# Decoder layer on one core: attention values turned to token order by masked copies and products, and a reordered tail

## What was changed

- An item's values stay on the chip. ScalarE copies `vn` four times into `vsel`, each time scaled by a column of 0 and 1 (`row_of`) that keeps the rows of one token of four; sixteen products of 64 x 64 by 64 x 128 (`wo8`, the output weight repeated by rows) add up to the projected values in token order. `o_scr`, `vtm`, `valT` and their transfers go.
- The loop's later parts come one step earlier (item s-3 instead of s-4, and so on), and VectorE's order in a step is values, sums of exponentials, residual sum, router.
- The tail's powers come for sets of 2, 3, 3, 3, 2 and 2 tiles, each ahead of the last store of the set before; every tile has a buffer of its own (`y3` in the space of `nB`).
- One Gelu on a single column runs after the last Exp.
- `wo8` (128 x 1024 floats) is loaded behind `mk`.

```diff
+SETS = ((0, 2), (2, 5), (5, 8), (8, 11), (11, 13), (13, 15))
...
+    row_of = (np.arange(P)[:, None] // CH % TOK == np.arange(TOK)[None, :]).astype(np.float32)
...
 SyncE
+                    sp.dma_start(wo8[:, :, :], a["wo8"]).then_inc(sem("mk_in"), 16)
...
-                    need(sp, "valT_tr", d - 2)
-                    need(sp, "o_stored", d, 32, 32)
-                    sp.dma_start(vtm[:, par, :], o_scr[bass.ds(d * P * C, P * C)].rearrange("(t c) -> t c", c=C)).then_inc(slot_sem("vtm_in", par), 16)
...
-                    need(sp, "vn_done", e, 2, 2)
-                    for u in range(2):
-                        dst = o_scr[bass.ds((e * 2 + u) * SEQ * C, SEQ * C)].rearrange("(h r k d) -> (r k) h d", h=H, r=TOK, d=DK)
-                        sp.dma_start(dst, vn[u * SEQ:(u + 1) * SEQ, :, :].rearrange("p g (w d) -> p (g w) d", d=DK)).then_inc(sem("o_stored"), 16)
...
 GpSimd
-                b, d, q = s - 1, s - 4, s - 6
+                b, d, q = s - 1, s - 3, s - 5
...
-            for k in range((TILES + 1) // 2 + 1):
-                if 2 * k < TILES:
-                    pair_rstd(k)
-                if k:
-                    for t in range(2 * k - 2, min(2 * k, TILES)):
-                        tile_store(t)
+            set_rstd(0)
+            for k, (lo, hi) in enumerate(SETS):
+                for t in range(lo, hi):
+                    if t == hi - 1 and k + 1 < len(SETS):
+                        set_rstd(k + 1)
+                    tile_store(t)
...
 TensorE
-                b, c, d = s - 1, s - 2, s - 4
-                r, q6 = s - 5, s - 6
+                b, c, d = s - 1, s - 2, s - 3
+                r, q5 = s - 4, s - 5
...
-                    need_slot(pe, "vtm_in", d, par)
-                    need(pe, "y2_done", d - 1)
-                    pe.transpose(ps[:, 0, 0:P], vtm[:, par, :], ident[:, :]).then_inc(sem("valT_tr"), 1)
...
-                    need(pe, "valT_ev", d)
-                    pe.matmul(ps[:, 0, P:2 * P], valT[:, :], xwT[:, 3, :], start=True, stop=True).then_inc(sem("wo_done"), 1)
...
+                    need(pe, "vsel_done", d)
+                    need(pe, "y2_done", d - 1)
+                    for k in range(DK):
+                        for u in range(2):
+                            half_p = slice(u * SEQ, (u + 1) * SEQ)
+                            mm = pe.matmul(ps[half_p, 0, P:2 * P], vsel[half_p, d % 2, k, :, :].rearrange("p h r -> p (h r)"), wo8[half_p, k, :],
+                                           start=(k == 0), stop=(k == DK - 1))
+                    mm.then_inc(sem("wo_done"), 1)
...
 ScalarE
+                    need(act, "vn_done", d, 2, 2)
+                    need(act, "wo_done", d - 2)
+                    for k in range(TOK):
+                        mm = act.activation(vsel[:, d % 2, :, :, k].rearrange("p d h -> p h d"), vn[:, :, :].rearrange("p g (w d) -> p (g w) d", d=DK),
+                                            ACT.Identity, scale=route[:, ROW_OF + k:ROW_OF + k + 1])
+                    mm.then_inc(sem("vsel_done"), 1)
...
-                if live(d):
-                    need(act, "valT_tr", d)
-                    act.activation(valT[:, :], ps[:, 0, 0:P], ACT.Copy).then_inc(sem("valT_ev"), 1)
...
+            act.wait_ge(sem("lsum_done"), ITEMS)
+            act.activation(gt[:, 0, 0:1], nhalf[:, :], ACT.Gelu).then_inc(sem("gelu_ready"), 1)
...
 VectorE, phase_bc (y2_sum holds the residual sum and the moments)
-                if live(d):
-                    need(dve, "x1o_done", d)
-                    need(dve, "y2c_done", d - 1)
-                    need(dve, "wo_done", d)
-                    dve.tensor_tensor(y2[:, :], ps[:, 0, P:2 * P], x1[:, at(d), :].rearrange("p o c -> p (o c)"), ALU.add).then_inc(sem("y2_done"), 1)
-                    moments(1, "ln2", d, y2[:, :])
                 if live(c):
                     values(c)
+                if live(b):
+                    sums(b)
+                if live(d):
+                    y2_sum(d)
...
-                if live(b):
-                    sums(b)
...
+            normed = 0
+            for t in range(TILES):
+                tile_sum(t)
+                if t > SETS[normed][1] - 1:
+                    for k in range(*SETS[normed]):
+                        tile_norm(k)
+                    normed += 1
+            for k in range(SETS[normed][0], TILES):
+                tile_norm(k)
...
+        "wo8": np.tile(np.asarray(inputs["L0_xattn_wo_w"]).T.reshape(CH, DK, C), (2 * TOK, 1, 1)),
```

More of the change, by code:

```diff
@@ L45 @@
 QK_SIZE = 2 * PAIRS * P * P
+ROW_OF = 2 * E + 1 + P
 WARM_UP = 10
 FILLERS = 8
+SETS = ((0, 2), (2, 5), (5, 8), (8, 11), (11, 13), (13, 15))
+SET_OF = [k for k, (lo, hi) in enumerate(SETS) for _ in range(lo, hi)]
 R_SPLIT = ((0, 1), (1, 4), (4, 8))
@@ L104, in const_tables @@
     part[np.arange(3 * E), E + np.repeat(np.arange(3), E)] = 1.0
-    return {"c_slot": slot, "c_route": np.concatenate([prio, base, run, tri], axis=1), "c_part": part, "c_fill": fill, "c_ids": ids,
+    return {"c_slot": slot, "c_route": np.concatenate([prio, base, run, tri, row_of], axis=1), "c_part": part, "c_fill": fill, "c_ids": ids,
             "c_left": left, "c_right": right.reshape(R0, H * SEQ)}
@@ L113, in build @@
     v_scr = nc.dram_tensor("v_scr", [ITEMS * P * C], FP32, kind="Internal").ap()
-    o_scr = nc.dram_tensor("o_scr", [ITEMS * P * C], FP32, kind="Internal").ap()
     bkt = nc.dram_tensor("bkt", [E * CAP, ROW], FP32, kind="Internal").ap()
@@ L145, in build @@
         br = sb("br", [BIAS_ROWS, 2, H * SEQ], BF16)
-        xwT = sb("xwT", [C, 4, C])
+        xwT = sb("xwT", [C, 3, C])
+        wo8 = sb("wo8", [P, DK, C])
         qb = sb("qb", [C, 1])
@@ L167, in build @@
         exp_g = sb("exp_g", [3 * E, OVER], BF16)
-        route = sb("route", [P, 2 * E + 1 + P])
+        route = sb("route", [P, 2 * E + 1 + P + TOK])
         slot = sb("slot", [SLOTS, SLOT_W])
@@ L212, in build @@
         vn = sb("vn", [P, HP, 2 * DK])
-        vtm = sb("vtm", [P, 2, C])
-        valT = sb("valT", [C, P])
+        vsel = sb("vsel", [P, 2, DK, H, TOK])
         y2 = sb("y2", [P, C])
@@ L243, in build @@
         gtT = sb("gtT", [P, 2, F])
[L244 to L248, removed]
+        st3 = sb("st3", [P, TILES, 6])
+        mv3 = sb("mv3", [P, TILES, 2])
+        ve3 = sb("ve3", [P, TILES])
+        rs3 = sb("rs3", [P, TILES])
         land = gT[0:RUNS, :, :].rearrange("p h c -> p (h c)")[:, 0:RUN * ROW]
         yo = zs[:, 0:TILES, :]
+        y3 = nB[:, :, :].rearrange("p s (t c) -> p (s t) c", c=C)[:, 0:TILES, :]
         ps = ctx.enter_context(nc.psum_tensor("ps", [P, 8, 512], FP32))
@@ L405, in phase_b @@
             def phase_b(s, par):
-                b, e, d = s - 1, s - 3, s - 4
-                if live(d):
-                    need(sp, "valT_tr", d - 2)
-                    need(sp, "o_stored", d, 32, 32)
-                    sp.dma_start(vtm[:, par, :], o_scr[bass.ds(d * P * C, P * C)].rearrange("(t c) -> t c", c=C)).then_inc(slot_sem("vtm_in", par), 16)
+                b = s - 1
                 if live(b):
@@ L419, in phase_b @@
                         sp.dma_start(dst[:, w], src[w]).then_inc(slot_sem("vbd_in", 1 - par), 16)
-                if live(e):
-                    need(sp, "vn_done", e, 2, 2)
-                    for u in range(2):
-                        dst = o_scr[bass.ds((e * 2 + u) * SEQ * C, SEQ * C)].rearrange("(h r k d) -> (r k) h d", h=H, r=TOK, d=DK)
-                        sp.dma_start(dst, vn[u * SEQ:(u + 1) * SEQ, :, :].rearrange("p g (w d) -> p (g w) d", d=DK)).then_inc(sem("o_stored"), 16)
             load_qk(0, 0)
@@ L443, in _ @@
             sp.dma_start(land, xt[0:RUNS, 0:RUN, :].rearrange("p r c -> p (r c)")).then_inc(sem("land_in"), 16)
-            for s in range(5, ITEMS + 4):
+            for s in range(5, ITEMS + 1):
                 load_qk(s, s % 2)
@@ L537, in _, with set_rstd @@
             pool.tensor_tensor(wg_r[:, :], wg_m[:, :], nhalf[:, 0:1].to_broadcast([P, E]), ALU.pow).then_inc(sem("wgr_done"), 1)
-            for s in range(4, ITEMS + 6):
+            for s in range(4, ITEMS + 5):
                 phase_b(s, s % 2)
[L541 to L544, removed]
+            def set_rstd(k):
+                lo, hi = SETS[k]
+                pool.wait_ge(sem("ln3_dve"), 3 * hi)
+                pool.tensor_tensor(rs3[:, lo:hi], ve3[:, lo:hi], nhalf[:, 0:1].to_broadcast([P, hi - lo]), ALU.pow).then_inc(sem("ln3_rstd"), 1)
             def tile_store(t):
@@ L753, in phase_bc @@
                             mm.then_inc(sem("SB_done"), 1)
[L754 to L760, removed]
-                if live(d):
-                    need_slot(pe, "vtm_in", d, par)
-                    need(pe, "y2_done", d - 1)
-                    pe.transpose(ps[:, 0, 0:P], vtm[:, par, :], ident[:, :]).then_inc(sem("valT_tr"), 1)
+                if live(q5):
+                    need(pe, "oh_done", q5)
+                    need(pe, "pos_done", q5 - 1)
```

(71 more changed lines are left out.)

## The computation

```python
# cross-attention; 16 heads of DK = 8. The split is a plain reshape, not a transpose
Q = (q @ wq_w.T + wq_b).reshape(b, H, 64, DK)      # K and V in the same way
attn = softmax(scores + attn_mask) * attn_mask1
val = einsum('bhqk,bhkd->bhqd', attn, V).reshape(b, 64, 128)
x = layernorm(x + val @ wo_w.T + wo_b)
# experts: one of 8 per token
h = gelu(x @ W1[idx] + b1[idx]);  o = (h @ W2[idx] + b2[idx]) * score
x = layernorm(x + o)
```

## Where the time went without the edit

| | before |
|---|---|
| median of 3 runs | 275.28 us (274.89 to 278.27) |
| the profiled execution's own time / its span | 277.6 us / 275.4 us |
| mean granted TensorE clock | 0.847 |
| PE / PEld busy | 226.0 us (82%) / 162.4 us (59%) |
| DVE / ACT / POOL busy | 166.8 / 112.4 / 103.7 us |
| DMA packets, of these under 512 B | 73913, 61929 |
| chain that ended last | PE 40%, DVE 14%, issue 13%, POOL 13%, DMA 8%, SPq 6% |

### Profiler output for the unedited kernel

One profiled execution on the slowest core, in us unless ns is written; L12 is line 12 of the kernel. 1 busy time (PEld: TensorE's weight loads), 2 busy tenths in 40 slices (PEclk: granted clock), 3 DMA queues, 4 the chain that ended last, 5 costly groups with the idle time before them and its releaser, 6 DMA issues.

```text
span 275.4 us, 4853 instructions
## 1 busy us (share of the span) xinstructions
PE 226.0 (82%) x1683; PEld 162.4 (59%) x1683; DVE 166.8 (61%) x455; ACT 112.4 (41%) x254; POOL 103.7 (38%) x110
## 2 busy tenths in 40 slices
PE   7879998999999989898969187599968447999940
PEld 3757474757575747564859177487956323587620
DVE  0666566666676776857493653669694543076660
ACT  1220523444444435358671643466442220455410
POOL 7001403030303030213373356548967222128675
PEclk9999999999999999998666656888695755599985
DMA  4953705011414141991960739979032100531000
GB/s 157 294 189 70 287 2 155 4 47 62 164 62 164 59 166 60 218 99 41 126 67 0 122 47 165 88 54 95 22 28 38 22 20 19 152 103 34 21 23 2
DMA packets 73913, 24.44 MB, mean 89 GB/s; under 512 B 61929, under 2 KB 70568, under 8 KB 73762
## 3 DMA queue, kind: packets, MB, share of 16 engines
q1 hardware_dynamic: 71554, 21.40, 38.4%
q0 software_dynamic: 864, 1.33, 1.6%
q10 hardware_dynamic: 1472, 1.41, 1.5%
HBM read 13.78 MB, written 10.53 MB: 88 GB/s over the span
## 4 chain that ended last, share of the span: by engine, by line
PE 40%; DVE 14%; issue 13%; POOL 13%; DMA 8%; SPq 6%; ACT 3%; POOLq 1%; ACTq 0%; DVEq 0%
PE ps L658 5%; PE ps L799 5%; PE ps L644 4%; POOL out L548 4%; PE ps L614 4%; PE ps L603 4%; SPq L402 3%; PE ps L634 3%; DMA vtm<-o_scr 3%; DMA wo<-in_wo 3%; POOL nB L516 3%; POOL nA L488 2%; PE ps L828 2%; DVE zs L1220 2%; POOL rs L544 2%
## 5 line engine op out<-in xcount | busy, mean ns | idle before, releaser
L488 POOL TENSOR_TENSOR nA<-eA,iA 128x1024 f32<-128x1024 f32 x8 | 15.5, 1932 | 83.2 <-DVE iA L1178 83.2
L614 PE MATMUL ps<-mT,xTa 128*64 128x512 f32 x128 | 29.2, 597 | 3.7 <-DVE zs L1220 3.7
L959 ACT ACTIVATE Zs<-ps 128x512 f32<-128x512 f32 x32 | 18.8, 597 | 28.3 <-PE ps L614 28.3
L799 PE MATMUL ps<-vbd,pT 128*128 128x128 f32 x128 | 23.7, 362 | 5.8 <-ACT pT L1006 5.7
L799 PEld LDWEIGHTS ps<-vbd,pT 128*128 128x128 f32 x128 | 22.8, 276 | 6.4 <-issue 6.4
L603 PE MATMUL ps<-xTa,gT 128*128 128x128 f32 x224 | 26.4, 276 | 0.0
L603 PEld LDWEIGHTS ps<-xTa,gT 128*128 128x128 f32 x224 | 25.6, 192 | 1.0 <-issue 1.0
L506 POOL TENSOR_TENSOR pA<-sB,mB 128x512 f32<-128x512 f32 x16 | 17.0, 1061 | 18.3 <-DVE mB L1277 18.2
L516 POOL TENSOR_TENSOR nB<-eA,mk 128x512 f32<-128x512 f32 x16 | 20.3, 1293 | 7.1 <-ACT eA L1019 7.0
L1236 DVE TENSOR_REDUCE mA<-ps 128x16 f32<-128x1024 f32 x8 | 9.8, 1225 | 17.1 <-PE ps L644 15.2
L614 PEld LDWEIGHTS ps<-mT,xTa 128*64 128x64 f32 x128 | 9.3, 136 | 17.9 <-issue 13.5
(11 more groups left out here) (199 smaller groups left out, 459.1 us busy)
## 6 DMA issues: line engine op xcount, KB each, us to landing
bkt<-xt SPq DMA_DIRECT2D x8, 520.0 KB, 3.4
qk_scr<-qk SPq DMA_DIRECT2D x8, 384.0 KB, 2.4
qk<-qk_scr SPq DMA_DIRECT2D x16, 192.0 KB, 5.3
w<-in_w SPq DMA_DIRECT2D x1, 2048.0 KB
xt<-in_c_fill SPq DMA_DIRECT2D x1, 975.0 KB, 6.2
wq<-in_wq SPq DMA_DIRECT2D x2, 258.0 KB, 3.8
wk<-in_wk ACTq DMA_DIRECT2D x2, 256.0 KB, 3.6
xTa<-in_xT SPq DMA_DIRECT2D x2, 256.0 KB, 4.3
```

The costliest lines, as they stand in the source:

```text
L488: pool.tensor_tensor(nA[:, par, :].rearrange("p (h k) -> p h k", k=SEQ), eA[:, :, :], over(iA[:, :], SEQ), ALU.mult).then_inc(sem("nA_done ...
L614: mm = pe.matmul(ps[w * SEQ:(w + 1) * SEQ, k, :], xTa[:, j, b * SEQ:(b + 1) * SEQ], mT[:, w, n * 4:(n + 1) * 4, :], start=True, stop=True)
L799: mm = pe.matmul(val[:, :, q * 2 * DK:(q + 4) * 2 * DK], pTB[:, q, :], vv[:, :, 0:8 * DK], start=True, stop=True)
L959: act.activation(Zs[:, b, g:g + 4, :].rearrange("p g e -> p (g e)"), bank((q + 2) % 4), ACT.Copy).then_inc(sem("Z_ev"), 1)
```

## A guess before measuring

It took waits on the values' trip through memory to bound the loop, and GpSimd the tail: 275.3 - 4.9 - 5 - 1 - 3.5 - 1 + 0.5 = 260.4 us; predicted 260.5, between 251 and 269.

## Timing with the edit

Slower: a run takes 2.3% more time than it did.

| | before | after |
|---|---|---|
| median | 275.26 us (274.89 to 278.27) | 281.86 us (281.69 to 282.92) |
| ratio, 95% interval | | 1.0228 (1.0162 to 1.0293) |
| the profiled execution's own time / its span | 277.6 us / 275.4 us | 281.98 us / 280.1 us |
| mean granted TensorE clock | 0.847 | 0.867 |
| PE / PEld busy | 226.0 / 162.4 us | 238.1 / 174.0 us |

The kernel is slower by 2.3% (1.6 to 2.9). Tables give medians over all runs; ratios leave disturbed runs out, so they need not equal the quotient of two medians.

What follows compares the result with a forecast made beforehand.

Steps and rivals of the forecast that it cites:

- The loop's period, taken as 16.4 us, to shrink by 1 us in all: Cross-attention loop: the steady period of 16.4 us hardly shrinks, as TensorE is already busy most of it; 1 us back.
- the copies (1.3 us): ScalarE in the loop: four added masked copies near 0.3 us each, about 1.3 us.
- the products (2.8 us): TensorE in the loop: sixteen half-array products cost like eight value products if halves overlap, 2.8 us an item.
- The halves overlap: TensorE: if half-array products overlap, eight pairs cost like the eight value products, 11.0 us for four items.
- 5 us back from the stretch where TensorE waited for the transfer, 162 to 176 us: Loop, 161.97 to 176.37 us, waits through SyncE's queue and a vtm load: 5 of 14.4 us back.
- 4.9 us back at the last item: Loop's end: the last item's trip through memory, 8.96 us, becomes 4.1 us of copies and products, 4.9 less.
- 3.5 us in the tail: Tail, where GpSimd sets the end: six powers instead of eight, each ahead of a store, give 3.5 us.
- 1 us from the early Gelu table: Tail: loading the Gelu table early gives about 1 us.
- The way to the other side: Loop: halves don't overlap, ScalarE waiting for values stretches six periods by 3 us each: 281 us; slower by over 2%: 0.04.

## Review

### Why the prediction was wrong

The prediction was 260.5 us, between 251 and 269, with a chance of 0.04 for slower by over 2%. Measured were 281.86 us, 2.3% above the kernel before. The main cause: in the new order ScalarE's list has the router's Exp of one item ahead of the masked copies for the item two behind it, and that Exp now waits for this later item's value product and value sums, for the sums of exponentials, for the residual sum behind them and for the router. ScalarE stood idle for it for 34.1 us (12.7 us before), the four rounds from item 1 to item 5 took 11.1 to 12.5 us each (7.1 to 10.4 before), and TensorE, which had to wait for ScalarE, ran the value products behind these waits at 1.2 GHz (granted clock 0.50 to 0.52). With the Exp alone moved behind the copies the kernel took 271.95 us, 9.9 us less, the same instructions; the same move in the kernel before changed nothing (ratio 1.0041, 0.9999 to 1.0083).

- **The loop's period, taken as 16.4 us, to shrink by 1 us in all.** This is the step that failed: from item 1 to item 7 the rounds took 65.0 us instead of 53.3, 11.7 us more. The 16.4 us were read from value sums that stood on the chain of waits (181.8, 198.5, 214.6 us; they are starts, not ends, and 198.5 is that of a sum's second half). The chain shows only the instructions it passes through, and it skips whole rounds: the engine's timeline has the value sums at 181.8, 188.9, 198.2, 205.3 and 214.6 us, 7.1 to 9.3 us apart. In a round twice as long as the real one, 2 us more on ScalarE seem to find room. In the real one they did not: the four rounds behind item 3 grew from 32.8 to 41.4 us.
- **What was not looked at: in what order each engine does its list.** The prediction priced the copies (1.3 us) and the products (2.8 us) and got both right: 1.39 us and, by the clock, 1.96 to 3.02 us. It didn't say what the residual sum, moved behind the value sums and the sums of exponentials, would do to the router, and what stands behind the router's Exp on ScalarE. Lists of this kind are worked off strictly in order; the Trainium skill says so of ScalarE ("Perfetto Trace Analysis", Tensor Engine Instruction: "ACT/DVE/GPSIMD are strict FIFO"). The trace agrees: 6.61 us of idle ScalarE ahead of a 0.21 us Exp, with the input of the next copies there 4.1 us before they start.
- **The halves overlap.** This held. At the high clock an item's sixteen half-size products took 1.96 us, the eight full value products beside them 2.02 us. The Trainium skill states it as a rule ("TensorEngine Tiling (Array Packing)", Key Properties: tiles operate independently), and this trace agrees. The products were not the loss: with half of them left out the kernel took 281.59 us, no difference, as VectorE's two sums of 2.1 us cover most of them.
- **5 us back from the stretch where TensorE waited for the transfer, 162 to 176 us.** Nothing came in the changed kernel: from item 1's value sum to item 3's it took 23.6 us instead of 20.5. Its lead of 3.1 us at item 3 is what was left of 6.2 us at item 1, won before the first load of `vtm` by three ScalarE copies that moved behind a step of the loop, which the prediction did not price. With only the values' way changed the stretch took 17.2 us, so the term was worth 3.2 us in the old order. (The trip takes three queue entries an item, two stores and a load, not five.)
- **4.9 us back at the last item.** From the end of its value sums to its residual sum it takes 8.0 us instead of 9.0, only 1.0 less. The sizes are near, 1.37 us of copies and 3.0 us of products, but the copies begin 3.0 us after the values are there, at 223.68 instead of 220.7 us, behind the same Exp of an earlier item.
- **3.5 us in the tail.** Nothing came. In the kernel before with this part alone the ratio is 0.9993 (0.9945 to 1.0041). GpSimd saved 0.9 us of powers and waited 1.8 us longer for normed tiles.
- **1 us from the early Gelu table.** About 0.2 us came. The load took 1.28 us, at 238.14 us in the trace before, but the first matrix product, which the first Gelu needs, ran beside it until about 239.2 us. Gelu began 2.3 us after the tail's first transpose before and 2.0 us after. The Trainium skill has the size ("ScalarE: Activation LUTs", What ACT_TABLE_LOAD costs: about 1283 ns), and the trace agrees; what counts is what the load stands beside.
- **The way to the other side.** It was named with 281 us: halves that don't overlap, and a ScalarE that waits for the values before the qr copy and stretches each of six periods by 3 us. The halves did overlap. The copies ahead of the qr copy did lie on the chain, but in the stretched rounds the values were there already (at 166.8 us for copies that began at 170.88); the Exp ahead of the copies held them up. So the figure's nearness to 281.86 us is in good part luck. All of slower by over 2% was given a chance of 0.04.

Keeping the values on the chip did not cost anything: that alone, in the old order, took 274.29 us (ratio 0.9935, 0.987 to 1.0), and from item 1 to item 7 its rounds took 48.7 us, against 53.3 before. With the Exp moved the whole change took 271.95 us (0.9847, 0.9734 to 0.996), but those rounds still took 55.1 us. In its trace, whose span is 5.5 us shorter than before, the gain is the lead at item 1 (5.8 us) and 1.5 us behind the last value sum, less 1.8 us in the rounds. How much of the 9.9 us is the wait itself and how much the clock that TensorE lost with it was not parted: the wait for x on TensorE was 5.8 us in four rounds, and the granted clock from 165 to 205 us was 0.70, against 0.83 with the Exp moved.

### What to carry to other kernels

Before an order is changed, write down for the new one, engine by engine, what stands directly behind each instruction that waits long, and look for a circle through two engines' lists. Here a 0.2 us instruction that waited up to 4.4 us a time cost nothing where what stood behind it wasn't needed yet, and where it was, waits of up to 6.6 us cost 10 us in all. Take a loop's period from one instruction's starts in the timeline, not from the chain of waits, which can skip rounds. A saving on one engine, such as six powers for eight or an early table load, counts only after what it stood beside is known.

### What the runs showed of the hardware

- Waits of one to two microseconds ahead of TensorE often went with a low clock behind them, but not always. In the changed kernel TensorE waited 1.17 to 1.89 us for x ahead of four value products, and each took 3.69 to 3.76 us at a granted clock of 0.50 to 0.52. With the Exp moved, x cost no wait between 170 and 210 us: four value products took 2.02 to 2.84 us (granted clock 1.00 to 0.68) and one 3.59 us (0.54). In the same kernel one that had waited 1.65 us for the copy `pT`, at 153.4 us, took 2.02 us (1.00).
- From 165 to 205 us the granted clock was 0.70 in the changed kernel, 0.80 before, 0.83 with the Exp moved and 0.93 with only the values' way changed. With half of the products left out, where TensorE waited 4.8 us for x in that stretch (4.4 in the changed kernel) and 1.7 us for the router (0.2), it stayed at 0.70.
- Four masked copies of 128x128 in a row took 1.39 us, one alone 0.50 to 0.53 us: back to back each adds about 0.3 us.
- The table load stood at 1.28 us from 238.14 us, and the first Gelu began at 239.44 us, with nothing between them.
